# A graph network kernel on one core: another order of instructions in the index stage, one x chunk instead of two ahead of the first gates, and the row numbers of slots ahead of the branch

### Which function is being tuned?

```python
agg = einsum('ij,jh,ijh->ih', adj, x, T)             # T: edge table as (512, 512, 128)
ir, iz, in_ = split(agg @ w_ih.T + b_ih, 3)
hr, hz, hn = split(x @ w_hh.T + b_hh, 3)
r = sigmoid(ir + hr); z = sigmoid(iz + hz)
x = ln(x + (1 - z) * tanh(in_ + r * hn) + z * x)
h = einsum('ni,hid->hnd', x, W)                      # 4 heads of 32
energy = leaky_relu(s_src[:, :, None] + s_dst[:, None, :], 0.2)   # h times the two halves of a
attention = softmax(where(adj > 0, energy, -9e15))
x = ln(x + reshape(einsum('hij,hjd->hid', attention, h), (512, 128)))
```

### Which lines change?

It moves instructions; none is added or taken away, and four matmuls of 128 columns in `hidden(0)` become one of 512. In the index stage the transposes of x come behind `ranks(2)`, those of w_hh behind `ranks(3)`, and `index`, `select` and the x rows follow each other more closely; VectorE makes the third part of x (`split_x(2)`) and the bias sum later. ScalarE has the copy of xT behind `keep_turned(3)`, the attention columns and the first two sums ahead of hn, and wT behind all sums. The row numbers of the slots (`s_rrp`, `s_rr`, `newrow`) are made ahead of the branch. Inside the branch the chunk pair 4, 5 is split: the x rows of chunk 4 stand ahead of the first gates and those of chunk 5 behind them.

```diff
--- before.py
+++ after.py
@@ -406,33 +406,35 @@
             keep_degree(2)
             positions(1)
             keep_turned(2)
-            act.wait_ge(s_xTp, 1)
-            nc.scalar.copy(xT[:].rearrange("h t p -> h (t p)"), bank[0]).then_inc(s_xT, 1)
             bits(3)
             keep_degree(3)
             positions(2)
             keep_turned(3)
+            act.wait_ge(s_xTp, 1)
+            nc.scalar.copy(xT[:].rearrange("h t p -> h (t p)"), bank[0]).then_inc(s_xT, 1)
+            positions(3)
             act.wait_ge(s_hhp, 1)
             nc.scalar.copy(whhT[:].rearrange("h g p -> h (g p)"), bank[0][:, 0:3 * P]).then_inc(s_hhT, 1)
-            positions(3)
             bits(0)
+            act.wait_ge(s_ac, 16 * NH)
+            act.wait_ge(s_head, 1)
+            nc.scalar.activation(a_bd[:, 0], headmask[:], ACT.Copy, scale=a_col[:, 0:1])
+            nc.scalar.activation(a_bd[:, 1], headmask[:], ACT.Copy, scale=a_col[:, 1:2]).then_inc(s_abd, 1)
+            sums(0)
+            sums(1)
             act.wait_ge(s_hnp, 1)
             act.wait_ge(s_bias, 32)
             nc.scalar.activation(hn_sb[:].rearrange("h t p -> h (t p)"), bank[1], ACT.Identity, bias=bias_h[:, 2:3])\
                 .then_inc(s_hn, 1)
-            for t in range(2):
-                sums(t)
+            sums(2)
+            sums(3)
+            keep_xr(0)
+            act.wait_ge(s_rrp, 1)
+            nc.scalar.copy(rrow[:, 1:VS + 1], bank[7][0:16, 0:VS]).then_inc(s_rr, 1)
             act.wait_ge(s_ihp, 1)
             nc.scalar.copy(wT[:].rearrange("h g p -> h (g p)"), bank[1]).then_inc(s_ihT, 1)
-            for t in range(2, Q):
-                sums(t)
-            act.wait_ge(s_ac, 16 * NH)
-            act.wait_ge(s_head, 1)
-            nc.scalar.activation(a_bd[:, 0], headmask[:], ACT.Copy, scale=a_col[:, 0:1])
-            nc.scalar.activation(a_bd[:, 1], headmask[:], ACT.Copy, scale=a_col[:, 1:2]).then_inc(s_abd, 1)
             act.wait_ge(s_wap, 1)
             nc.scalar.copy(wa, bank[1][:, 0:2 * NH]).then_inc(s_wa, 1)
-            keep_xr(0)
             keep_xr(1)
             act.wait_ge(s_brz, 1)
 
@@ -483,8 +485,6 @@
                 keep_xr(3)
                 keep_xr(4)
                 keep_xr(5)
-                act.wait_ge(s_rrp, 1)
-                nc.scalar.copy(rrow[:, 1:VS + 1], bank[7][0:16, 0:VS]).then_inc(s_rr, 1)
                 act.wait_ge(s_emp, 1)
                 nc.scalar.copy(empty16[:], empty[:]).then_inc(s_emp16, 1)
                 keep_agg(1)
@@ -678,55 +678,54 @@
             pe.wait_ge(s_gap, 2)
             index(0)
             turn(2)
-            pe.wait_ge(s_x, 16)
-            for t in range(Q):
-                mm = nc.tensor.transpose(bank[0][:, t * P:(t + 1) * P], x_il[:, t], ident[:])
-            mm.then_inc(s_xTp, 1)
             index(1)
             base(2)
             select(2)
             select(3)
             ranks(2)
+            pe.wait_ge(s_x, 16)
+            for t in range(Q):
+                mm = nc.tensor.transpose(bank[0][:, t * P:(t + 1) * P], x_il[:, t], ident[:])
+            mm.then_inc(s_xTp, 1)
+            select(4)
+            turn(3)
+            base(3)
+            index(2)
+            select(5)
+            select(6)
+            ranks(3)
             pe.wait_ge(s_whh, 16)
             pe.wait_ge(s_xT, 1)
             for k in range(3):
                 mm = nc.tensor.transpose(bank[0][:, k * P:(k + 1) * P], whh_sb[:, k], ident[:])
             mm.then_inc(s_hhp, 1)
-            index(2)
-            select(4)
-            turn(3)
-            base(3)
+            index(3)
+            select(7)
+            index(4)
+            select(8)
+            source_rows(0)
+            select(9)
+            index(5)
             hidden(2, bank[1], range(0, 1))
-            index(3)
-            select(5)
-            select(6)
-            ranks(3)
             hidden(2, bank[1], range(1, 2))
+            index(6)
             hidden(2, bank[1], range(2, 3))
             hidden(2, bank[1], range(3, 4)).then_inc(s_hnp, 1)
-            index(4)
-            source_rows(0)
-            select(7)
-            select(8)
-            hidden(0, bank[0], range(0, 1))
-            hidden(0, bank[0], range(1, 2))
-            index(5)
-            select(9)
             source_rows(1)
             target_rows(0)
-            index(6)
+            source_rows(2)
+            pe.wait_ge(s_idx, len(IDX))
+            pe.wait_ge(s_rw, 1)
+            for t in range(Q):
+                first = 64 * (1 - t % 2)
+                mm = nc.tensor.matmul(bank[7][0:16, first:first + CAP], row_w[:, 16 * t:16 * t + 16], rows_of(t),
+                                      start=(t == 0), stop=(t == Q - 1), skip_group_check=True)
+            mm.then_inc(s_rrp, 1)
             pe.wait_ge(s_wih, 32)
             pe.wait_ge(s_hn, 1)
             for k in range(3):
                 nc.tensor.transpose(bank[1][:, k * P:(k + 1) * P], wih_sb[:, k], ident[:])
             nc.tensor.transpose(bank[1][:, 3 * P:4 * P], wcat[:, 0:H], ident[:]).then_inc(s_ihp, 1)
-            source_rows(2)
-            hidden(0, bank[0], range(2, 3))
-            hidden(0, bank[0], range(3, 4))
-            pe.wait_ge(s_ihT, 1)
-            pe.wait_ge(s_abd, 1)
-            nc.tensor.matmul(bank[1][:, 0:2 * NH], wT[:, 3], a_bd[:].rearrange("p k n -> p (k n)"),
-                             start=True, stop=True).then_inc(s_wap, 1)
             pe.wait_ge(s_basec, Q)
             pe.wait_ge(s_bits, Q)
             pe.wait_ge(s_sum, Q)
@@ -734,10 +733,15 @@
                              start=True, stop=True).then_inc(s_totp, 1)
             source_rows(3)
             target_rows(1)
+            pe.wait_ge(s_ihT, 1)
+            pe.wait_ge(s_abd, 1)
+            nc.tensor.matmul(bank[1][:, 0:2 * NH], wT[:, 3], a_bd[:].rearrange("p k n -> p (k n)"),
+                             start=True, stop=True).then_inc(s_wap, 1)
+            source_features(2)
             pe.wait_ge(s_wa, 1)
             pe.wait_ge(s_ones, 3)
             nc.tensor.matmul(bank[1][:, 0:H + 2 * NH], part128[:], wcat[:], start=True, stop=True).then_inc(s_cmp, 1)
-            source_features(2)
+            hidden(0, bank[0], range(Q))
             pe.wait_ge(s_wcc, 1)
             hidden(1, bank[1], range(Q))
             pe.wait_ge(s_flag, 1)
@@ -765,18 +769,13 @@
                     mm.then_inc(s_agg, 1)
 
                 aggregate(0)
-                source_features(3)
+                source_rows(4)
                 pe.wait_ge(s_aggT, 1)
                 gates(0)
+                source_rows(5)
+                target_rows(3)
                 source_features(4)
                 source_features(5)
-                pe.wait_ge(s_idx, len(IDX))
-                pe.wait_ge(s_rw, 1)
-                for t in range(Q):
-                    first = 64 * (1 - t % 2)
-                    mm = nc.tensor.matmul(bank[7][0:16, first:first + CAP], row_w[:, 16 * t:16 * t + 16], rows_of(t),
-                                          start=(t == 0), stop=(t == Q - 1), skip_group_check=True)
-                mm.then_inc(s_rrp, 1)
                 raw_x1(0)
                 pe.wait_ge(s_xgc, len(XGROUP))
                 project(0)
@@ -1045,30 +1044,30 @@
             row_onehot(1)
             dve.wait_ge(s_toff, Q)
             edge_index(0)
-            split_x(2)
-            edge_index(1)
             keep_base(2)
             held_slots(2)
+            edge_index(1)
+            row_onehot(2)
             col_onehot(2)
-            row_onehot(2)
             col_onehot(3)
-            edge_index(2)
             col_onehot(4)
             keep_base(3)
             held_slots(3)
-            edge_index(3)
+            edge_index(2)
             row_onehot(3)
             col_onehot(5)
             col_onehot(6)
+            edge_index(3)
+            split_x(2)
+            col_onehot(7)
             edge_index(4)
+            col_onehot(8)
+            col_onehot(9)
+            edge_index(5)
+            edge_index(6)
             dve.wait_ge(s_bias, 32)
             link(nc.vector.tensor_tensor(bias_rz[:], bias_i[:, 0:2], bias_h[:, 0:2], ALU.add))
             nc.vector.tensor_scalar(bias_rz[:], bias_rz[:], 0.5, None, ALU.mult).then_inc(s_brz, 1)
-            col_onehot(7)
-            col_onehot(8)
-            edge_index(5)
-            col_onehot(9)
-            edge_index(6)
             dve.wait_ge(s_totp, 1)
             link(nc.vector.tensor_copy(totals[:], bank[6][:, 0:2 * Q]))
             nc.vector.tensor_reduce(most[:], totals[:, 0:Q], AX, ALU.max)
@@ -1076,6 +1075,9 @@
             link(nc.vector.tensor_tensor(same[:], both[:, 0:1], both[:, 1:2], ALU.is_equal))
             nc.vector.scalar_tensor_tensor(flag[:], most[:], float(CAP), same[:], ALU.is_le, ALU.mult).then_inc(s_flag, 1)
             nc.vector.tensor_scalar(empty[:], tot_in[:, 3], 0.0, None, ALU.is_equal).then_inc(s_emp, 1)
+            dve.wait_ge(s_rr, 1)
```

(5 more changed lines are left out.)

### What did one profiled run look like?

One profiled execution on the slowest core, in us unless ns is written; L12 is line 12 of the kernel. 1 busy time (PEld: TensorE's weight loads), 2 busy tenths in 40 slices (PEclk: granted clock), 3 DMA queues, 4 the chain that ended last, 5 costly groups with the idle time before them and its releaser, 6 DMA issues.

```text
span 63.3 us, 1552 instructions
## 1 busy us (share of the span) xinstructions
PE 43.2 (68%) x569; PEld 37.7 (60%) x569; DVE 40.5 (64%) x155; ACT 27.3 (43%) x63; POOL 13.0 (21%) x26
## 2 busy tenths in 40 slices
PE   0001599942996992999998997985998899940000
PEld 0000469742885891968987694885896799930000
DVE  3877899867757510434033997796678919999720
ACT  0812667936098049450249534765391046000100
POOL 1920002837848686000000005000000000000000
PEclk9999999999999999999999999999999999999655
DMA  0575991030230211200000000000000240000032
GB/s 0 167 151 172 379 238 14 5 75 8 65 67 21 65 41 41 41 10 0 0 0 0 0 0 0 16 0 0 0 10 0 55 110 0 10 0 10 0 86 85
DMA packets 4617, 3.08 MB, mean 49 GB/s; under 512 B 2016, under 2 KB 3808, under 8 KB 4608
## 3 DMA queue, kind: packets, MB, share of 16 engines
q1 hardware_dynamic: 3488, 2.30, 12.7%
q0 software_dynamic: 320, 0.66, 4.4%
q10 hardware_dynamic: 800, 0.00, 0.7%
HBM read 2.43 MB, written 0.26 MB: 43 GB/s over the span
## 4 chain that ended last, share of the span: by engine, by line
DVE 34%; issue 22%; PE 22%; ACT 7%; DMA 6%; POOLq 3%; DVEq 1%; ACTq 0%
DMA adj_i<-in_adj 6%; DVE colhot L1011 4%; PE bank L577 4%; PE bank L555 3%; PE bank L587 2%; PE bank L611 2%; ACT h_parts L465 2%; ACT negm L395 2%; DVE prefix L1032 2%; DVE st L1140 2%; PE bank L632 2%; DVE x1n L1249 2%; PE bank L812 2%; POOLq L39 2%; DVE vals L1228 2%
## 5 line engine op out<-in xcount | busy, mean ns | idle before, releaser
L347 POOL DMA_INDIRECT edge<-in_L_gnn_edge_table,eidx x10 | 9.9, 989 | 11.6 <-DVE eidx L1019 9.8
L611 PE MATMUL bank<-x_parts,colhot 128*128 128x128 bf16 x120 | 8.2, 219 | 0.2 <-ACT xr L400 0.2
L611 PEld LDWEIGHTS bank<-x_parts,colhot 128*128 128x128 f16 x120 | 7.4, 97 | 0.7 <-issue 0.4
L812 PE MATMUL bank<-h_parts,colhot 128*128 128x128 bf16 x120 | 7.6, 218 | 0.0
L812 PEld LDWEIGHTS bank<-h_parts,colhot 128*128 128x128 f16 x120 | 7.1, 96 | 0.2
L1011 DVE TENSOR_TENSOR colhot<-bank,slot_mid 128x512 f16<-128x512 f32 x8 | 5.3, 681 | 0.5 <-PE bank L577 0.5
L632 PE MATMUL bank<-xT,whhT 128*128 128x128 f32 (+1 forms) x18 | 3.7, 326 | 1.1 <-ACT whhT L416 1.1
L536 PE MATMUL bank<-prefix,upper 128*128 128x2 f16 x1 | 0.2, 163 | 5.8 <-DVE prefix L1032 5.8
L400 ACT COPY xr<-bank 128x512 f32<-128x512 f32 (+1 forms) x6 | 3.2, 547 | 1.5 <-PE bank L620 1.5
L457 ACT ACT_TABLE_LOAD x3 | 3.8, 1283 | 0.1
L577 PE MATMUL bank<-rowhot,posm 128*128 128x128 f16 (+1 forms) x48 | 3.7, 227 | 0.2 <-DVE rowhot L1000 0.2
(11 more groups left out here) (181 smaller groups left out, 107.0 us busy)
## 6 DMA issues: line engine op xcount, KB each, us to landing
adj_i<-in_adj SPq DMA_DIRECT2D x4, 256.0 KB, 5.5
x_parts<-in_x SPq DMA_DIRECT2D x1, 256.0 KB, 6.0
x1n<-x SPq DMA_DIRECT2D x4, 64.0 KB, 2.1
out<-out_sb SPq DMA_DIRECT2D x2, 128.0 KB, 2.3
whh_sb<-in_L_gnn_w_hh SPq DMA_DIRECT2D x1, 192.0 KB, 6.5
wih_sb<-in_L_gnn_w_ih SPq DMA_DIRECT2D x1, 192.0 KB, 5.9
edge<-in_L_gnn_edge_table,eidx POOLq DMA_INDIRECT x10, 2.7
wcat<-in_L_gnn_W SPq DMA_DIRECT2D x1, 64.0 KB, 6.3
```

Of the source, the lines that this page charges most:

```text
L347: nc.gpsimd.indirect_dma_start(out=edge[:, c], out_offset=None, in_=edge_table, in_offset=bass.IndirectOffsetOnAxis(ap=eidx[:, c:c + 1], a ...
L611: nc.tensor.matmul(x_bank[k % 2][:, i * P:(i + 1) * P], cols_at(jb, c), x3[:, s, jb], start=(jb == 0 and s == 0), stop=(jb == Q - 1 and s ...
L812: mm = nc.tensor.matmul(hg_at(c), cols_at(jb, c), h3[:, s, jb], start=(g == 0 and s == 0 and c % 4 == 0 and jb == 0), stop=False, skip_gro ...
```

### How long did it take before?

| | before |
|---|---|
| time, median of 3 runs | 64.84 us (64.51 to 65.05) |
| the profiled execution, time and span | 65.12 us, 63.3 us |
| PE (TensorE matmul) busy | 43.2 us, 68% |
| DVE (VectorE) busy | 40.5 us, 64% |
| ACT (ScalarE) busy | 27.3 us, 43% |
| POOL (GpSimd) busy | 13.0 us, 21% |

### Faster or slower?

Faster: a run takes 4.6% less time than it did.

The kernel with the change takes 61.96 us (median of 10 runs, 61.52 to 62.93) against 64.85 us (64.51 to 66.35): ratio 0.9543, 95% interval 0.9508 to 0.9577. Some executions of one kernel take about 1 us more than its quickest, so every ratio here goes by the quick ones, while the traces of the full change (62.51 us) and of the two kernels that come last under the experiments (64.88 and 64.49 us) are of longer ones.

A forecast was written before the change was run, and what follows sets the result against it. Until the branch no one engine was taken as the bound, since TensorE, VectorE and ScalarE hand chunks on in fixed order. 1.5 + 0.3 = 1.8 us off 64.84 gave 63.0 us; predicted 63.1 us, range 62.2 to 64.3.

The forecast's parts named there:

- the price of moving the row numbers: Ahead of the branch: the row-number matmuls are new on TensorE there and take 0.71 us off the 3.16 us.
- TensorE's waits set the stage, some 0.9 us of them stay: Ahead of the branch: sums and flag are ready early, TensorE's own work ends the stage, some 0.9 us remain as waits.
- The first aggregation starts 1.5 us earlier: Ahead of the branch: 3.16 - 0.71 = 2.45 us, less some 0.9 us of other waits, gives about 1.5 us.
- the 3.16 us: TensorE idle before the first aggregation: 0.86 us before chunk 2 and 3 indices, 1.12 on the w_hh copy, 1.18 before the small projection.
- Of the 0.78 us that leave the way to the first gates, 0.48 us come back by the last x copy, and 0.3 us stay: Inside the branch: half of 1.55 us of source rows leaves; product 9 and statistics wait for the x copy; 0.3 us kept.
- The new-row comparison gives nothing, since VectorE waits for GpSimd behind it: Inside the branch: the comparison leaves VectorE, which waited 0.31 us for GpSimd's rstd behind it, so no gain.
- What follows stays: After 38.88 us in the trace of before: everything stays as it was, no gain.

The follow-up runs named there:

- the two kernels that come last under the experiments: Kernel before with only ScalarE's four sums and attention columns ahead of the wT copy: 64.33 us; kernel before with only the new order through the last edge index: 63.34 us.

### Why the prediction gave the right way and too small a gain

The main cause of the gain is the new order ahead of the branch, which closes TensorE's waits: its idle time between `ranks(1)`, the ranking matmuls of the second tile, and the first aggregation fell from 3.82 to 0.85 us. This order alone, with everything in the branch as before, took 62.31 us against 64.83 (ratio 0.9642); that is 2.3 of the 2.9 us.

The forecast of 63.1 us came from three terms: 1.5 us ahead of the branch, 0.3 us from the first aggregation to the first statistics, and nothing from there to the first use of rstd, the result of GpSimd's power. The step that failed is the price of moving the row numbers. Their matmuls were charged in full, 0.71 us, to the stage ahead of the branch, and nothing was credited where they left. With the rest of the change in place and the row numbers left inside the branch the kernel took 62.03 us (ratio 0.9554), with them moved 61.96 us (0.9543). By the two intervals, each 0.2 us wide to either side, the move costs about nothing, where the sum had 0.71 us; this is most of the 1.1 us that the forecast lacked. In the traces of these two kernels it costs 0.41 us ahead of the branch, where part of the matmuls fills a wait of TensorE for ScalarE's last sum, and gives back 0.28 us up to the statistics and 0.24 us behind them.

- *TensorE's waits set the stage, some 0.9 us of them stay.* Right: 0.85 us of idle time stayed. The flag is ready at 24.2 us, TensorE has no marked wait from there to the first aggregation at 27.04 us, and taking the row-number matmuls out of this stage again shortened it by 0.41 us; so it is TensorE's line and not the flag that ends it. The gain seems to have two parts, a late one (ScalarE's sums and attention columns ahead of its copy of the transposed weights, wT, alone in the kernel before: ratio 0.9822, interval 0.9675 to 0.9969) and an early one (the new order up to the last edge index: 0.9759, interval 0.9636 to 0.9881); the intervals are too wide to size them.
- *The first aggregation starts 1.5 us earlier.* Near, and in part by luck. Without the row numbers the term was 3.16 - 0.9 = 2.26 us, and the new order alone gained 2.3 us of time. With them the stage lost 1.82 us. But the 3.16 us were three waits, and TensorE's idle time was 3.82 us: a fourth, 0.66 us for VectorE's last one-hots, was left out. In the trace after, most of that was taken back by TensorE's slow rate, which lasted longer (`ranks(2)`, the third tile's ranking matmuls, took 1.27 us instead of 0.71). Between two traces with the quick rise the stage without row numbers lost 3.09 us (20.08 to 16.99), between two with the late one 2.46 us (20.31 to 17.85); by its start the first aggregation came 2.5 us earlier in both pairs.
- *Of the 0.78 us that leave the way to the first gates, 0.48 us come back by the last x copy, and 0.3 us stay.* The 0.78 us was right: aggregation to gates went from 2.89 to 2.09 us. With the split alone 0.38 us came back and 0.4 us of time stayed, near the forecast but by another mechanism: the second chunk and the row-number matmuls stand ahead of the transposes of y on TensorE, and VectorE waits for these. In the full change the row numbers are out of that line, gates to transposes take 4.81 us as before (4.80), and the stretch from the aggregation to the statistics lost 0.70 us, so that only 0.08 us came back. These are the last x copy's: it ends at 34.27 us, product 9, the last product of edge and x rows, starts at 34.30 us and the statistics follow it without a wait. The mechanism that the forecast named is there, and its price is 0.08 us and not 0.48.
- *The new-row comparison gives nothing, since VectorE waits for GpSimd behind it.* Wrong. VectorE's wait was partly made by VectorE's own work: with the comparison and the multiplication of newrow beside it GpSimd's power took 0.95 us, without them 0.72 us, and putting only these two back brought 0.95 us back and lengthened the way to rstd by 0.23 us, in the trace; the times do not resolve it. The Trainium skill, SBUF — State Buffer, section "Who interferes with whom", says that a VectorE instruction with two SBUF inputs contends with a GpSimd instruction that reads SBUF. The comparison has two SBUF inputs, and the traces agree with the page, though they do not separate it from the multiplication, which overlaps the power as well. The page also says that the loser blocks fully; of that the runs show only the 0.23 us.
- *What follows stays.* Right: 20.60 us from the first use of rstd to the first output instruction in both.

The sum by the traces: 1.82 + 0.70 + 0.23 = 2.75 us, where the prediction had 1.5 + 0.3 + 0. The range, 62.2 to 64.3 us, was set around that sum and ended 0.24 us above the time.

### What carries over to other kernels?

When several engines pass work round, take the idle time of the engine that ends the stage from a window (length less busy time), not from the longest waits alone, and lay out the new order against that. When work is moved from one stretch to another, book it twice: as a cost where it goes, less the waits that it fills there, and as a gain where it leaves, for a neighbouring edit may need exactly that room. And an engine's wait for another is not always slack: its own work may be what slows the other.

### What did the runs show of the hardware that was not expected?

- GpSimd's power on 128x2 elements took 0.72 us with VectorE idle beside it, and 0.95 to 0.96 us beside VectorE's 16x385 comparison of two SBUF inputs and the multiplication behind it, in all seven kernels here that ran them together.
- TensorE's rate rose at different moments in executions of the same code. The same eight selecting and four ranking matmuls of the third tile took 0.62 and 0.71 us in the trace of before, and 1.02 and 1.27 us in that of the kernel with the chunk split alone, which has the same code up to there; the granted clock reads 1.00 in both. 1.02 and 1.27 us is what such groups took in another trace where the granted clock read 0.54. In the old order the late rise added 1.09 us of busy time and only 0.23 us to the stage (20.08 to 20.31 us), since the waits took it up; in the new order, between two kernels alike up to the branch, it added 0.83 us of busy time and 0.86 us to the stage (16.99 to 17.85 us). So a line with few waits shows the clock in its time, and the granted clock of a profile does not always show it: the durations of like groups have to be read.
- With the old TensorE order the granted clock was 0.54 for 3.3 us in one trace (ScalarE's sums moved, nothing else), near the 1.2 GHz of the lower of two levels, after a stretch of 1.6 us in which TensorE was busy for 0.48 us, waiting for the whhT copy. The ranking group there took 1.27 us against 0.71 us in the trace of before. The same wait of 1.12 us stands in two other traces, of before and of the chunk split alone, and those stages read 1.00. The new order no longer has that wait; that it prevents such falls was not tried.
